# The second product of a fused recurrence and quantised FFN: six of eight token groups by seven quarter products instead of three

## The chip, the cores and the metric

The kernel runs on one core of one Trainium2 chip. The metric is the device time of one execution in microseconds (us). The median of three runs of the kernel before is 480.62 (480.49 to 481.61).

## What is computed

A recurrence of 2048 steps (two sequences, width 512) makes hidden states; they go through a feed-forward layer whose activations and weights are quantised, and the result is added to x. Cut to what matters here:

```python
def quant_linear(x, w, b):
    xq, s_in = quant_act_uint8(x)            # one scale for the whole tensor
    wq, s_w = quant_weight_int8_perchannel(w)
    bq = quant_bias_int32(b, s_in, s_w)
    return jnp.einsum('btd,fd->btf', xq, wq) + bq

states = scan(tanh(x @ Wx + b + h @ Wh))     # (2, 2048, 512)
h = relu(quant_linear(states, w1, b1))       # (2, 2048, 2048): the first product
y = x + quant_linear(h, w2, b2)              # (2, 2048, 512): the second product
```

The scale of h needs the maximum over all of h, so the second product starts when the whole first one is done.

## The kernel before

The 4096 tokens are cut into eight groups of 512 columns (GTOK). h of a group is 16 tiles of 128 rows x 512 in f32 (4 MB). Four groups' worth stay in SBUF (`keep`), the last one partly in PSUM, and three (5, 6, 7: `SPILLED`) are stored to DRAM and are fetched back in quarters of 1 MB, `fetch(0)` to `fetch(11)`, into places that other groups leave free.

**The second product** (TensorE's loop at line 1089) takes the groups in the order `ORDER`; the n-th entry is position n here. There are two ways to do a group.

*Plain* (`second_products`, line 1050): ScalarE and VectorE turn pairs of h tiles into 16-bit integers in a ring of eight tiles (`ring_pair`, lines 1374 and 1877); TensorE does 16 x 4 matmuls of 512 columns into banks 4 to 7 (line 1012); VectorE scales each output tile and adds it to x (`output`, line 1859), the fourth one with a scaling by ScalarE (`scale_output`, line 1399). TensorE waits for each pair of hidden tiles on its own.

*By quarters* (`products_by_quarters`, line 1068): rows, columns and the summed index are halved, and seven products of half size stand for eight (Strassen's scheme in Winograd's form). ScalarE makes all eight pairs of integers in place (`whole_pairs`, line 1390), VectorE makes four differences of their halves (`first_sums`, `second_sums`, lines 1908 and 1915), and TensorE does 7 x 16 matmuls of 256 columns (line 1062) into three banks: a "chain" bank that four products add up in, a plain one, and a third one. After each product VectorE scales the two half tiles of the bank and adds them to one quarter of x (`take`, line 1923); a product may go on in a bank only when the earlier content has been taken, and TensorE's first product waits until all eight pairs are made:

```python
pe.wait_ge(whole_made, (i + 1) * PAIRS)
if i > 0:
    pe.wait_ge(y_ready, Y_RING + (BY_QUARTERS[i - 1] + 1) * KT)
```

Before the change positions 2, 4 and 6 go by quarters (groups 0, 1 and 2, all kept) and 0, 1, 3, 5 and 7 plain (4, 3, 5, 6 and 7). So groups in banks 0 to 2 and in banks 4 to 7 take turns.

**The order of the transfers** is written out by hand on SyncE's queue (lines 597 to 614). The x tiles of a group lie in one of two buffers, `xb(n)`; GpSimd adds the second bias to them (line 654) and counts `xb_ready`. For each position SyncE stores its four output tiles (`store`, line 584, issued at line 587 when `y_ready` counts them), then loads the x tiles of position n + 2 into the same buffer (`load_again`, line 589, issued at line 594 once the four stores of n have landed), and then issues fetches (line 581), each behind waits for the place to be free:

```python
fetches = {0: (0, 1), 1: (2, 3, 4), 2: (5, 6, 7), 3: (8, 9), 4: (10, 11)}
for n in range(GROUPS):
    if n == 0:
        for k in fetches[0]:
            fetch(k)
    store(n)
    if n + 2 < GROUPS:
        load_again(n + 2)
    for k in fetches.get(n, ()) if n > 0 else ():
        fetch(k)
```

Fetches 0 and 1 wait until all pairs of position 0 have been read, 2 to 5 until those of position 1 have, 6 to 9 for seven quarter products (the first group by quarters), 10 and 11 for fourteen.

Of the kernel before, what the change touches and what calls it, by code (L numbers as in the profile page):

```python
# [9 lines left out]
F16 = mybir.dt.float16  # L10
U16 = mybir.dt.uint16
# [6 lines left out]
P = 128  # L18
BATCH, T, D, F = 2, 2048, 512, 2048
KT = D // P  # L20
# [27 lines left out]
GTOK = 512  # L48
# [37 lines left out]
LAST = 4  # L86
# [24 lines left out]
LAST_TURN = GROUPS - 1  # L111

SECOND_UNCHECKED = 2
ORDER = (LAST, 3, 0, 5, 1, 6, 2, 7)
BY_QUARTERS = (2, 4, 6)
PLAIN = (0, 1, 3, 5, 7)
HALF_F = FT // 2
CHAIN_BANK, PLAIN_BANK, OTHER_BANK = 0, 1, 2
TAKEN = 5
FIRST_BANK = (0, 1, 2, 3, 0, 1, 6, 4, 5, 2, 3, 0, 1, 6, 4, 5)  # L120
SCALE_ROW_BANK, SCALE_BANK = 0, 1
# [50 lines left out]
def rnn_ffn_program(nc, xT, h0T, wx, wh, bT, w1, b1T, w2, b2T, ident, yT):  # L172
    with ExitStack() as ctx:
# [12 lines left out]
        def part(at, words, dtype=F32):  # L186
            area = arena[:, at:at + words]
            return area if dtype == F32 else area.bitcast(dtype)
# [77 lines left out]
            return part(at, 2 * GTOK).rearrange("p (e t) -> p e t", e=2)  # L266


        def whole_ints(g, pair):
            return part(keep_at + g * keep_words + pair * GTOK, GTOK, U16).rearrange(  # L270
                "p (e t) -> p e t", e=2)

        def whole_part(g, c, t):
            half = part(keep_at + g * keep_words + c * HALF_F * GTOK // 2, HALF_F * GTOK // 2, F16)
            return half.rearrange("p (f t u) -> p f t u", f=HALF_F, t=2)[:, :, t, :]

        def whole_sum(g, m):
            at = keep_at + g * keep_words + keep_words // 2 + (m - 1) * HALF_F * HALF // 2
            return part(at, HALF_F * HALF // 2, F16).rearrange("p (f u) -> p f u", f=HALF_F)
        y_scaled = part((last_tiles + KT) * GTOK, GTOK)  # L280
        assert (last_tiles + KT + 1) * GTOK <= keep_at
        assert Q_SLOT[LAST] * KT * GTOK // 2 >= last_tiles * GTOK
# [222 lines left out]
        def _(sp):  # L505
# [61 lines left out]
            def fetch(k):  # L567
                s, n = k // QUARTERS, k % QUARTERS
                if k < 2:
                    sp.wait_ge(relu_ready, PAIRS - len(OWN))  # L570
                    sp.wait_ge(own_ready, len(OWN))
                elif k < 2 + QUARTERS:
                    sp.wait_ge(relu_ready, 2 * (PAIRS - len(OWN)))
                    sp.wait_ge(own_ready, 2 * len(OWN))
                else:

                    sp.wait_ge(quarter_made, 7 if k < 2 + 2 * QUARTERS else 14)
                sp.wait_ge(spilled[n], 16 * SPILL)
# [21 lines left out]
            sp.wait_ge(relu_ready, 1)  # L600
            sp.wait_ge(own_ready, 1)
            load_again(1)
            fetches = {0: (0, 1), 1: (2, 3, 4), 2: (5, 6, 7), 3: (8, 9), 4: (10, 11)}
            for n in range(GROUPS):
                if n == 0:
                    for k in fetches[0]:
                        fetch(k)
                store(n)
                if n + 2 < GROUPS:
                    load_again(n + 2)  # L610
                for k in fetches.get(n, ()) if n > 0 else ():
                    fetch(k)
            for d in range(KT):
                sp.wait_ge(y_stored[d], 16 * GROUPS)
# [44 lines left out]
        def _(pe):  # L659
# [399 lines left out]
            def quarter_product(at, weights, hidden_quarter, first=False):  # L1059
                for f in range(HALF_F):  # L1060
                    for j in range(2):
                        mm = nc.tensor.matmul(bank[:, at, j * HALF:(j + 1) * HALF],  # L1062
                                              weights[:, f, j * P:(j + 1) * P], hidden_quarter[:, f, :],
                                              start=(first and f == 0 and j == 0),
                                              stop=(f == HALF_F - 1), skip_group_check=True)
                mm.then_inc(quarter_made, 1)

            def products_by_quarters(i):
                g = ORDER[BY_QUARTERS[i]]
                pe.wait_ge(whole_made, (i + 1) * PAIRS)  # L1070
                if i > 0:
                    pe.wait_ge(y_ready, Y_RING + (BY_QUARTERS[i - 1] + 1) * KT)
                quarter_product(CHAIN_BANK, w2_part(0, 0), whole_part(g, 0, 0), first=True)
                quarter_product(PLAIN_BANK, w2_part(1, 0), whole_part(g, 1, 0), first=True)
                pe.wait_ge(w2_sums, 2)
                pe.wait_ge(whole_sums, 4 * i + 3)
                pe.wait_ge(quarter_taken, TAKEN * i + 1)
                quarter_product(CHAIN_BANK, w2_sum(1), whole_sum(g, 2))
                quarter_product(OTHER_BANK, w2_sum(0), whole_sum(g, 1), first=True)
                pe.wait_ge(w2_sums, 4)  # L1080
                pe.wait_ge(quarter_taken, TAKEN * i + 3)
                quarter_product(CHAIN_BANK, w2_sum(2), whole_sum(g, 3))
                pe.wait_ge(quarter_taken, TAKEN * i + 4)
                quarter_product(OTHER_BANK, w2_sum(3), whole_part(g, 1, 1))
                pe.wait_ge(whole_sums, 4 * i + 4)
                pe.wait_ge(quarter_taken, TAKEN * i + 5)
                quarter_product(CHAIN_BANK, w2_part(1, 1), whole_sum(g, 4))

            for n in range(GROUPS):
                if n in BY_QUARTERS:  # L1090
# [6 lines left out]
        def _(act):  # L1097
# [292 lines left out]
            def whole_pairs(i, first, end):  # L1390

                g = ORDER[BY_QUARTERS[i]]
                for pair in range(first, end):
                    if pair > 0:
                        act.wait_ge(whole_made, i * PAIRS + pair)
                    nc.scalar.activation(whole_ints(g, pair), keep[:, g, 2 * pair:2 * pair + 2, :],
                                         ACT.Relu, scale=s_hid_inv[:, 0:1]).then_inc(whole_made, 1)

            def scale_output(i):

                d = KT - 1
# [16 lines left out]
            whole_pairs(0, 6, 8)  # L1418
            ring_pair(1, 10)
            ring_pair(1, 14)  # L1420
            for i in range(len(BY_QUARTERS)):
                ring_pair(i + 2, 2)
                scale_output(i + 1)
                ring_pair(i + 2, 6)
                if i + 1 < len(BY_QUARTERS):
                    whole_pairs(i + 1, 0, PAIRS)
                ring_pair(i + 2, 10)
                ring_pair(i + 2, 14)


        @block.vector
        def _(dve):
# [475 lines left out]
            def first_sums(i):  # L1908

                g = ORDER[BY_QUARTERS[i]]  # L1910
                dve.wait_ge(whole_made, (i + 1) * PAIRS)
                difference(g, 1, whole_part(g, 0, 1), whole_part(g, 0, 0))
                difference(g, 3, whole_part(g, 1, 1), whole_part(g, 0, 1))

            def second_sums(i):

                g = ORDER[BY_QUARTERS[i]]
                dve.wait_ge(whole_sums, 4 * i + 1)
                difference(g, 2, whole_part(g, 1, 1), whole_sum(g, 1))
                dve.wait_ge(whole_sums, 4 * i + 3)  # L1920
                difference(g, 4, whole_part(g, 1, 0), whole_sum(g, 2))

            def take(i, made, r, t, at, done):
# [39 lines left out]
            first_sums(0)  # L1963
            second_sums(0)
            for i in range(len(BY_QUARTERS)):
                output(i + 1, range(KT))
                take(i, 1, 0, 0, CHAIN_BANK, quarter_taken)
                take(i, 2, 0, 0, PLAIN_BANK, quarter_taken)
                ring_pair(i + 2, OWN[0])
                take(i, 3, 0, 1, CHAIN_BANK, quarter_taken)  # L1970
                take(i, 4, 1, 1, OTHER_BANK, quarter_taken)
                ring_pair(i + 2, OWN[1])
                take(i, 5, 1, 1, CHAIN_BANK, quarter_taken)
                take(i, 6, 0, 1, OTHER_BANK, y_ready)
                take(i, 7, 1, 0, CHAIN_BANK, y_ready)
                ring_pair(i + 2, OWN[2])
                if i + 1 < len(BY_QUARTERS):
                    first_sums(i + 1)
                ring_pair(i + 2, OWN[3])
                if i + 1 < len(BY_QUARTERS):  # L1980
                    second_sums(i + 1)
            output(len(PLAIN) - 1, range(KT), last=True)


# [34 lines left out]
```

## Time and profile before

| | us |
|---|---|
| median of three runs | 480.62 |
| the profiled execution | 480.94 |
| its span, first to last instruction | 479.1 |
| the second product's first matmul | 369.69 |
| position 2 begins on TensorE | 397.52 |
| its last group begins on TensorE | 461.83 |

The profile is one execution; its times count from the first instruction of the span. PE is TensorE, DVE VectorE, ACT ScalarE, POOL GpSimd, SP SyncE; "q" behind an engine's name is its queue, which issues DMAs. "x" is a count of instructions, L a line of the kernel. Idle time and what ended it stand in brackets.

### The profile page before, as it was taken

How to read it: one execution, taken by the hardware profiler on the slowest of the kernel's cores; microseconds unless marked ns; L12 is line 12 of the kernel's file. 1: busy time of each engine (PE TensorE's matmuls, PEld its weight loads, DVE VectorE, ACT ScalarE, POOL GpSimd, SP SyncE). 2: the span in 40 equal slices, each digit the busy share in tenths (PEclk: the TensorE clock that was granted, in tenths of full speed). 3: DMA queues.
4: the chain of work that ended last, by engine and by line, in shares of the span. 5: the costliest groups of instructions: out<-in, count | busy, mean ns of one | idle time of the engine just before them, and what ended most of it. 6: DMA issues, size and time to landing. Idle time of an engine off the chain costs nothing.

```text
span 479.1 us, 8742 instructions
## 1 busy us (share of the span) xinstructions
PE 468.8 (98%) x3143; PEld 338.9 (71%) x3143; DVE 322.2 (67%) x525; ACT 247.0 (52%) x461; POOL 97.1 (20%) x69
## 2 busy tenths in 40 slices
PE   8999999999999999999989999999998999999997
PEld 3688888888999999999965444444443448576663
DVE  2789956368344445445588899988778797657642
ACT  0326454554333323323379788888885867265300
POOL 2833290300000000000000000000000875246532
PEclk9999999999999999999999999999999999999999
DMA  8984522200349000000000176720002667998883
GB/s 290 387 294 155 197 90 88 82 8 1 75 100 175 0 1 0 0 0 0 1 1 1 43 300 287 318 111 0 0 0 97 208 223 260 328 355 288 300 287 118
DMA packets 38174, 65.50 MB, mean 137 GB/s; under 512 B 19056, under 2 KB 19200, under 8 KB 34560
## 3 DMA queue, kind: packets, MB, share of 16 engines
q1 hardware_dynamic: 37472, 64.04, 38.9%
q10 hardware_dynamic: 576, 1.05, 0.6%
q8 instruction: 18, 0.29, 0.2%
q14 instruction: 12, 0.10, 0.1%
q0 software_dynamic: 96, 0.01, 0.0%
HBM read 39.93 MB, written 20.97 MB: 127 GB/s over the span
## 4 chain that ended last, share of the span: by engine, by line
PE 93%; DVE 3%; ACT 2%; DMA 1%; issue 1%; DVEq 0%; ACTq 0%
PE bank L881 21%; PE bank L678 18%; PE bank L1012 14%; PE bank L715 12%; PE bank L721 12%; PE bank L1062 8%; PE bank L705 3%; PE bank L763 3%; PE bank L741 1%; DMA arena<-x_t 1%; ACT arena L1245 1%; DVE slot_max L1621 1%; DVE arena L1615 1%; ACT arena L1251 0%; DVE arena L1873 0%
## 5 line engine op out<-in xcount | busy, mean ns | idle before, releaser
L654 POOL TENSOR_SCALAR arena<-arena,bq 128x512 f32<-128x512 f32 x32 | 56.2, 1773 | 316.8 <-DVEq L1950 275.8
L881 PE MATMUL bank<-arena,w_words 128*128 128x512 f16 (+1 forms) x512 | 112.5, 379 | 0.4 <-issue 0.4
L1251 ACT ACTIVATE arena<-bank,bq,s_bits 128x512 f32<-128x512 f32 (+1 forms) x126 | 90.2, 768 | 21.7 <-PE bank L881 16.0
L881 PEld LDWEIGHTS bank<-arena,w_words 128*128 128x128 f16 x512 | 49.5, 98 | 58.5 <-issue 0.9
L1833 DVE TENSOR_REDUCE hid_parts<-arena 128x1 f32<-128x1024 f32 x60 | 70.7, 1213 | 13.1 <-ACT arena L1251 12.8
L1012 PE MATMUL bank<-arena,w2t 128*128 128x512 f16 x320 | 69.8, 379 | 0.8 <-DVE arena L1896 0.8
L715 PE MATMUL bank<-arena 128*128 x512 | 63.5, 277 | 0.0
L721 PE MATMUL bank<-arena 128*128 x512 | 62.4, 275 | 0.0
L715 PEld LDWEIGHTS bank<-arena 128*128 128x128 f32 x512 | 59.7, 192 | 0.6 <-issue 0.4
L721 PEld LDWEIGHTS bank<-arena 128*128 128x128 f32 x512 | 59.7, 192 | 0.0
L1012 PEld LDWEIGHTS bank<-arena,w2t 128*128 128x128 f16 x320 | 31.1, 98 | 38.3 <-issue 1.3
L678 PE MATMUL bank<-arena,w_words 128*128 128x256 f32 x224 | 53.3, 382 | 0.0
L1570 DVE TENSOR_TENSOR bank<-bank,arena 128x128 f32<-128x128 f32 x80 | 24.0, 299 | 35.8 <-PE bank L721 26.9
L1219 ACT ACTIVATE arena<-bank 128x128 f32 (+1 forms) x80 | 22.2, 278 | 49.0 <-DVE bank L1570 46.6
L678 PEld LDWEIGHTS bank<-arena,w_words 128*128 128x128 f32 x224 | 41.6, 190 | 5.2
L1385 ACT ACTIVATE arena<-arena,s_hid_inv 128x1024 uint16<-128x1024 f32 x19 | 21.7, 1145 | 39.6 <-PE bank L1012 38.0
L678 PE MATMUL bank<-arena 128*128 128x256 f32 x168 | 40.2, 381 | 0.0
L1114 ACT ACTIVATE arena<-bank,b_sb 128x256 f32<-128x256 f32 x56 | 23.4, 468 | 29.9 <-PE bank L678 29.9
L678 PEld LDWEIGHTS bank<-arena 128*128 128x128 f32 x168 | 31.3, 190 | 4.4 <-issue 0.4
L1507 DVE TENSOR_TENSOR arena<-bank,arena 128x512 f32<-128x512 f32 x21 | 14.3, 690 | 25.6 <-PE bank L678 25.1
L1219 ACT ACTIVATE arena<-arena x48 | 14.9, 310 | 30.6 <-DVE arena L1563 26.6
L1563 DVE TENSOR_TENSOR arena<-bank,arena 128x128 f32 x48 | 14.0, 291 | 23.4 <-PE bank L721 22.9
(118 smaller groups left out, 491.0 us busy)
## 6 DMA issues: line engine op xcount, KB each, us to landing
spill<-arena SPq DMA_DIRECT2D x12, 1024.0 KB, 3.9
arena<-spill SPq DMA_DIRECT2D x12, 1024.0 KB, 8.2
arena<-w SPq DMA_DIRECT2D x8, 1024.0 KB, 5.1
arena<-x_t SPq DMA_DIRECT2D x32, 256.0 KB, 3.4
y_t<-arena SPq DMA_DIRECT2D x32, 256.0 KB, 5.8
arena<-x_t SPq DMA_DIRECT2D x7, 1024.0 KB, 9.3
arena<-x_t ACTq DMA_DIRECT2D x4, 256.0 KB, 5.8
arena<-wx SPq DMA_DIRECT2D x4, 256.0 KB, 5.3
```

The lines of the kernel that those rows point to most:

```text
L654: nc.gpsimd.tensor_scalar(xb(n)[:, d], xb(n)[:, d], bq2[:, d:d + 1], None, ALU.add).then_inc(xb_ready, 1)
L678: mm = nc.tensor.matmul(bank[:, at, j * HALF:(j + 1) * HALF], weights[:, k, j * P:(j + 1) * P], x_half[:, k, :], start=(first and j == 0 a ...
L715: nc.tensor.matmul(bank[:, at + j, 0:COLS], wh_sb[:, k, j * P:(j + 1) * P], state(k), start=(k == 0), stop=False)
L721: mm = nc.tensor.matmul(bank[:, at + j, 0:COLS], wh_sb[:, k, j * P:(j + 1) * P], state(k), start=False, stop=(k == KT - 1))
L881: return nc.tensor.matmul(bank[:, at, :], w1t[:, k, f * P:(f + 1) * P], states_in[:, k, :], start=(k == 0), stop=(k == KT - 1))
L1012: return nc.tensor.matmul(bank[:, 4 + d, :], w2t[:, f, d * P:(d + 1) * P], hq[:, f % HQ_RING, :], start=(f == 0), stop=(f == FT - 1))
L1062: mm = nc.tensor.matmul(bank[:, at, j * HALF:(j + 1) * HALF], weights[:, f, j * P:(j + 1) * P], hidden_quarter[:, f, :], start=(first and ...
L1114: nc.scalar.activation(out[:, :, j, :], bank[:, chain_bank(i), j * HALF:(j + 1) * HALF].rearrange("p (s c) -> p s c", c=COLS), ACT.Identit ...
L1219: nc.scalar.activation(dst(j), src(j), ACT.Tanh).then_inc(state_ready, 1)
L1251: return nc.scalar.activation(out[:, cols], bank[:, at, cols], ACT.Identity, bias=bq1[:, f:f + 1], scale=s1_bits[:, f:f + 1])
L1570: nc.vector.tensor_tensor(z, z, xw[:, s, j, :], ALU.add).then_inc(sum_ready, 1)
L1833: nc.vector.tensor_reduce(hid_parts[:, columns:columns + 1], source, AX_XY, ALU.max).then_inc(kept_seen, 1)
```

## The change

Positions 2 to 7 all go by quarters, first the kept groups (0, 1, 2), then the fetched ones (5, 6, 7); positions 0 and 1 stay plain. Consecutive groups use two sets of three banks, 0 to 2 and 4 to 6. The integers and differences of a group lie pair by pair: in the words of a pair of f32 tiles, first its two tiles of integers, then the same rows of two of the differences, so that a fetched group needs only its own places and no pair waits for the one before it. The differences are spread over the queue of VectorE between the takes, those of the next group among them. The fetches are spread anew. The core of the diff:

```diff
-ORDER = (LAST, 3, 0, 5, 1, 6, 2, 7)
-BY_QUARTERS = (2, 4, 6)
-PLAIN = (0, 1, 3, 5, 7)
+ORDER = (LAST, 3, 0, 1, 2, 5, 6, 7)
+BY_QUARTERS = (2, 3, 4, 5, 6, 7)
+PLAIN = (0, 1)
-CHAIN_BANK, PLAIN_BANK, OTHER_BANK = 0, 1, 2
+QUARTER_BANKS = ((0, 1, 2), (4, 5, 6))
...
+        def whole_half(g, c):
+            at = kept_at(g, c * HALF_F)
+            assert kept_at(g, c * HALF_F + QUARTERS) == at + quarter_words
+            return part(at, HALF_F * GTOK, F16).rearrange("p (a w e z) -> p a w e z", w=2, e=2, z=GTOK)
...
         def whole_part(g, c, t):
-            half = part(keep_at + g * keep_words + c * HALF_F * GTOK // 2, HALF_F * GTOK // 2, F16)
-            return half.rearrange("p (f t u) -> p f t u", f=HALF_F, t=2)[:, :, t, :]
+            return whole_half(g, c)[:, :, 0, :, t * HALF:(t + 1) * HALF]
 
         def whole_sum(g, m):
-            at = keep_at + g * keep_words + keep_words // 2 + (m - 1) * HALF_F * HALF // 2
-            return part(at, HALF_F * HALF // 2, F16).rearrange("p (f u) -> p f u", f=HALF_F)
+            held = whole_half(g, (m - 1) // 2)[:, :, 1, (m - 1) % 2, :]
+            return held.rearrange("p a (e u) -> p a e u", e=2)
...
-            fetches = {0: (0, 1), 1: (2, 3, 4), 2: (5, 6, 7), 3: (8, 9), 4: (10, 11)}
+            fetches = {0: (2, 3), 1: (4, 5), 2: (6, 7), 3: (8,), 4: (9, 10), 5: (11,)}
+            fetch(0)
+            fetch(1)
             for n in range(GROUPS):
-                if n == 0:
-                    for k in fetches[0]:
-                        fetch(k)
                 store(n)
                 if n + 2 < GROUPS:
                     load_again(n + 2)
-                for k in fetches.get(n, ()) if n > 0 else ():
+                for k in fetches.get(n, ()):
                     fetch(k)
...
             def products_by_quarters(i):
                 g = ORDER[BY_QUARTERS[i]]
                 pe.wait_ge(whole_made, (i + 1) * PAIRS)
-                if i > 0:
-                    pe.wait_ge(y_ready, Y_RING + (BY_QUARTERS[i - 1] + 1) * KT)
+                chain_at, plain_at, other_at = QUARTER_BANKS[i % 2]
+                if i == 1:
+                    pe.wait_ge(y_ready, Y_RING + (PLAIN[1] + 1) * KT)
+                elif i > 1:
+                    pe.wait_ge(y_ready, Y_RING + (BY_QUARTERS[i - 2] + 1) * KT)
...
                 for pair in range(first, end):
-                    if pair > 0:
-                        act.wait_ge(whole_made, i * PAIRS + pair)
-                    nc.scalar.activation(whole_ints(g, pair), keep[:, g, 2 * pair:2 * pair + 2, :],
+                    if g in SPILLED:
+                        act.wait_ge(fetched[2 * pair // QUARTERS], (SPILLED.index(g) + 1) * 16)
+                    nc.scalar.activation(whole_ints(g, pair), hidden_source(g, 2 * pair),
                                          ACT.Relu, scale=s_hid_inv[:, 0:1]).then_inc(whole_made, 1)
...
             for i in range(len(BY_QUARTERS)):
...
+                chain_at, plain_at, other_at = QUARTER_BANKS[i % 2]
+                more = i + 1 < len(BY_QUARTERS)
+                take(i, 1, 0, 0, chain_at, quarter_taken)
+                sum_3(i)
+                take(i, 2, 0, 0, plain_at, quarter_taken)
+                take(i, 3, 0, 1, chain_at, quarter_taken)
+                sum_4(i)
+                take(i, 4, 1, 1, other_at, quarter_taken)
+                take(i, 5, 1, 1, chain_at, quarter_taken)
+                if more:
+                    sum_1(i + 1)
+                take(i, 6, 0, 1, other_at, y_ready)
+                if more:
+                    sum_2(i + 1)
+                take(i, 7, 1, 0, chain_at, y_ready)
```

## Rows read from the trace of the kernel before

**Rows 1.** The page: TensorE's busy time and granted clock.

```profile
PE 468.8 (98%) x3143; PEld 338.9 (71%) x3143; DVE 322.2 (67%) x525; ACT 247.0 (52%) x461; POOL 97.1 (20%) x69
...
PEclk9999999999999999999999999999999999999999
```

**Rows 2.** Chain that ended last, in order, 360 to 480: start, us, what.

```profile
369.69 27.83 PE bank L1012 x128
397.52 12.23 PE bank L1062 x112
409.75 13.81 PE bank L1012 x64
...
461.83 11.88 PE bank L1012 x55
```

**Rows 3.** SyncE's own timeline, 350 to 480: start, us, line, what.

```profile
378.14 0.80 SPq L581 DMA_DIRECT2D arena<-spill  x2
382.62 3.27 SPq L587 DMA_DIRECT2D y_t<-arena  x4
...
399.44 2.59 SPq L594 DMA_DIRECT2D arena<-x_t  x4
402.15 1.33 SPq L581 DMA_DIRECT2D arena<-spill  x3
...
432.06 2.20 SPq L594 DMA_DIRECT2D arena<-x_t  x4
...
445.48 2.27 SPq L594 DMA_DIRECT2D arena<-x_t  x4
447.86 0.84 SPq L581 DMA_DIRECT2D arena<-spill  x2
...
460.33 2.19 SPq L594 DMA_DIRECT2D arena<-x_t  x4
462.57 14.32 SPq L587 DMA_DIRECT2D y_t<-arena  x8
```

**Rows 4.** Issue to landing of those begun at 378.6, 382.6, 402.2, 447.9, 462.6.

```profile
arena<-spill SPq DMA_DIRECT2D x1, 1024.0 KB, 7.3
...
y_t<-arena SPq DMA_DIRECT2D x1, 256.0 KB, 3.9
...
arena<-spill SPq DMA_DIRECT2D x1, 1024.0 KB, 6.7
...
arena<-spill SPq DMA_DIRECT2D x1, 1024.0 KB, 7.8
...
y_t<-arena SPq DMA_DIRECT2D x1, 256.0 KB, 4.5
```

**Rows 5.** Busy times by stretch; at the end granted clock, DMA share, GB/s.

```profile
382.00:384.00 2.00, 2.00 (x11) 0.81 (x10) 2.00 (x4) 0.29 (x1) 2.00 (x2) 1.00 0.99 414
...
432.00:434.00 2.00, 2.00 (x21) 1.79 (x20) 1.00 (x3) 1.94 (x3) 0.00 (x0) 1.00 0.59 172
```

**Rows 6.** ScalarE's timeline, 366 to 480.

```profile
394.17 1.15 ACT L1385 ACTIVATE arena<-arena,s_hid_inv 128x1024 uint16<-128x1024 f32 x1 [2.37 <-PE bank L1012]
```

**Rows 7.** VectorE's timeline, 366 to 480.

```profile
409.79 0.88 DVE L1933 SCALAR_TENSOR_TENSOR arena<-bank,s_bits,arena 128x256 f32<-128x256 f32 x2 [0.87 <-PE bank L1062]
...
412.25 2.35 DVE L1906 TENSOR_TENSOR arena<-arena 128x2048 f16<-128x2048 f16 x2
...
438.73 2.75 DVE L1906 TENSOR_TENSOR arena<-arena 128x2048 f16<-128x2048 f16 x2
...
473.81 2.72 DVE L1873 SCALAR_TENSOR_TENSOR arena<-bank,s_bits,arena 128x512 f32<-128x512 f32 x4 [5.94 <-PE bank L1012]
```

**Rows 8.** GpSimd's timeline, 366 to 480.

```profile
435.16 7.89 POOL L654 TENSOR_SCALAR arena<-arena,bq 128x512 f32<-128x512 f32 x4 [10.37 <-DMA arena<-x_t]
448.62 6.51 POOL L654 TENSOR_SCALAR arena<-arena,bq 128x512 f32<-128x512 f32 x4 [5.57 <-DMA arena<-x_t]
```

**Rows 9.** TensorE's timeline, 0 to 16.

```profile
1.36 3.15 PE L668 MATMUL bank<-arena 128*128 128x512 bf16 x7 [1.36 <-DVE arena L1438]
```

More of the change, by code:

```diff
@@ L266, in fetched_pair, with kept_at @@
             return part(at, 2 * GTOK).rearrange("p (e t) -> p e t", e=2)
+        def kept_at(g, f):
+            if g in SPILLED:
+                return places[SPILLED.index(g) * QUARTERS + f // QUARTERS] + f % QUARTERS * GTOK
+            return keep_at + g * keep_words + f * GTOK
+        def whole_half(g, c):
+            at = kept_at(g, c * HALF_F)
+            assert kept_at(g, c * HALF_F + QUARTERS) == at + quarter_words
+            return part(at, HALF_F * GTOK, F16).rearrange("p (a w e z) -> p a w e z", w=2, e=2, z=GTOK)
         def whole_ints(g, pair):
-            return part(keep_at + g * keep_words + pair * GTOK, GTOK, U16).rearrange(
-                "p (e t) -> p e t", e=2)
+            return part(kept_at(g, 2 * pair), GTOK, U16).rearrange("p (e t) -> p e t", e=2)
         def whole_part(g, c, t):
-            half = part(keep_at + g * keep_words + c * HALF_F * GTOK // 2, HALF_F * GTOK // 2, F16)
-            return half.rearrange("p (f t u) -> p f t u", f=HALF_F, t=2)[:, :, t, :]
+            return whole_half(g, c)[:, :, 0, :, t * HALF:(t + 1) * HALF]
         def whole_sum(g, m):
-            at = keep_at + g * keep_words + keep_words // 2 + (m - 1) * HALF_F * HALF // 2
-            return part(at, HALF_F * HALF // 2, F16).rearrange("p (f u) -> p f u", f=HALF_F)
+            held = whole_half(g, (m - 1) // 2)[:, :, 1, (m - 1) % 2, :]
+            return held.rearrange("p a (e u) -> p a e u", e=2)
         y_scaled = part((last_tiles + KT) * GTOK, GTOK)
@@ L1062, in quarter_product @@
                         mm = nc.tensor.matmul(bank[:, at, j * HALF:(j + 1) * HALF],
-                                              weights[:, f, j * P:(j + 1) * P], hidden_quarter[:, f, :],
+                                              weights[:, f, j * P:(j + 1) * P],
+                                              hidden_quarter[:, f // 2, f % 2, :],
                                               start=(first and f == 0 and j == 0),
@@ L1070, in products_by_quarters @@
                 pe.wait_ge(whole_made, (i + 1) * PAIRS)
-                if i > 0:
-                    pe.wait_ge(y_ready, Y_RING + (BY_QUARTERS[i - 1] + 1) * KT)
-                quarter_product(CHAIN_BANK, w2_part(0, 0), whole_part(g, 0, 0), first=True)
-                quarter_product(PLAIN_BANK, w2_part(1, 0), whole_part(g, 1, 0), first=True)
-                pe.wait_ge(w2_sums, 2)
+                chain_at, plain_at, other_at = QUARTER_BANKS[i % 2]
[3 more added lines that the diff above has]
+                    pe.wait_ge(y_ready, Y_RING + (BY_QUARTERS[i - 2] + 1) * KT)
+                quarter_product(chain_at, w2_part(0, 0), whole_part(g, 0, 0), first=True)
+                quarter_product(plain_at, w2_part(1, 0), whole_part(g, 1, 0), first=True)
+                pe.wait_ge(w2_sums, 2)
+                pe.wait_ge(whole_sums, 4 * i + 2)
+                pe.wait_ge(quarter_taken, TAKEN * i + 1)
+                quarter_product(chain_at, w2_sum(1), whole_sum(g, 2))
+                quarter_product(other_at, w2_sum(0), whole_sum(g, 1), first=True)
+                pe.wait_ge(w2_sums, 4)
                 pe.wait_ge(whole_sums, 4 * i + 3)
[L1077 to L1080, printed above, removed]
                 pe.wait_ge(quarter_taken, TAKEN * i + 3)
-                quarter_product(CHAIN_BANK, w2_sum(2), whole_sum(g, 3))
+                quarter_product(chain_at, w2_sum(2), whole_sum(g, 3))
                 pe.wait_ge(quarter_taken, TAKEN * i + 4)
-                quarter_product(OTHER_BANK, w2_sum(3), whole_part(g, 1, 1))
+                quarter_product(other_at, w2_sum(3), whole_part(g, 1, 1))
                 pe.wait_ge(whole_sums, 4 * i + 4)
                 pe.wait_ge(quarter_taken, TAKEN * i + 5)
-                quarter_product(CHAIN_BANK, w2_part(1, 1), whole_sum(g, 4))
+                quarter_product(chain_at, w2_part(1, 1), whole_sum(g, 4))
             for n in range(GROUPS):
@@ L1393, in whole_pairs @@
                 for pair in range(first, end):
-                    if pair > 0:
-                        act.wait_ge(whole_made, i * PAIRS + pair)
-                    nc.scalar.activation(whole_ints(g, pair), keep[:, g, 2 * pair:2 * pair + 2, :],
+                    if g in SPILLED:
+                        act.wait_ge(fetched[2 * pair // QUARTERS], (SPILLED.index(g) + 1) * 16)
+                    nc.scalar.activation(whole_ints(g, pair), hidden_source(g, 2 * pair),
                                          ACT.Relu, scale=s_hid_inv[:, 0:1]).then_inc(whole_made, 1)
@@ L1420, in _ @@
             ring_pair(1, 14)
[L1421 to L1428, printed above, removed]
+            whole_pairs(1, 0, 2)
+            scale_output(1)
+            whole_pairs(1, 2, PAIRS)
+            for i in range(2, len(BY_QUARTERS)):
+                whole_pairs(i, 0, PAIRS)
         @block.vector
@@ L1906, in difference, with sum_1, sum_2, sum_3 @@
                 nc.vector.tensor_tensor(whole_sum(g, m), a, b, ALU.subtract).then_inc(whole_sums, 1)
-            def first_sums(i):
+            def sum_1(i):
+                g = ORDER[BY_QUARTERS[i]]
+                dve.wait_ge(whole_made, i * PAIRS + PAIRS // 2)
+                difference(g, 1, whole_part(g, 0, 1), whole_part(g, 0, 0))
+            def sum_2(i):
                 g = ORDER[BY_QUARTERS[i]]
                 dve.wait_ge(whole_made, (i + 1) * PAIRS)
[L1912 to L1917, printed above, removed]
                 dve.wait_ge(whole_sums, 4 * i + 1)
                 difference(g, 2, whole_part(g, 1, 1), whole_sum(g, 1))
-                dve.wait_ge(whole_sums, 4 * i + 3)
+            def sum_3(i):
+                g = ORDER[BY_QUARTERS[i]]
+                difference(g, 3, whole_part(g, 1, 1), whole_part(g, 0, 1))
+            def sum_4(i):
+                g = ORDER[BY_QUARTERS[i]]
+                dve.wait_ge(whole_sums, 4 * i + 2)
                 difference(g, 4, whole_part(g, 1, 0), whole_sum(g, 2))
@@ L1962, in _ @@
             ring_pair(1, OWN[3])
-            first_sums(0)
-            second_sums(0)
+            sum_1(0)
+            sum_2(0)
+            output(1, range(KT))
             for i in range(len(BY_QUARTERS)):
[L1966 to L1982, printed above, removed]
+                chain_at, plain_at, other_at = QUARTER_BANKS[i % 2]
[13 more added lines that the diff above has]
+                take(i, 7, 1, 0, chain_at, y_ready)
 def kernel(**inputs):
```

## The prediction

> **What bounds the kernel now.** The page's busy times come first: PE works 468.8 us, 98% of the span of 479.1 [rows 1]. The chain of waits over the last 120 us says where [rows 2]: from 369.69 on every piece is PE's, two plain groups of together 27.83, then in turn a group by quarters (12.23) and a plain one (13.81), with nothing between them. The last plain group ends at 461.83 + 13.81 = 475.64, and the span 3.5 us later, with the last scaled tile and its store. So in this stage PE is the bound, and a plain group turned into quarters is worth 13.81 - 12.23 = 1.58 us.
>
> The third view is SyncE's own timeline [rows 3]; there the reader is to see a cycle that is about as long as a group. The x tiles of position n + 2 (a position is a place in ORDER, from 0) land in the buffer of position n, so line 594 waits for the stores of n. The fetches of line 581 are issued behind that load, and the next stores (line 587) queue behind the fetches. The loads begin at 399.44, 432.06, 445.48 and 460.33. The two cycles with two fetches each took 13.42 and 14.85; PE's mean group is 13.02. The landings [rows 4] show the queue: a first fetch behind a load lands 402.15 + 6.7 - 399.44 = 9.4 to 447.86 + 7.8 - 445.48 = 10.2 us after that load began; a load with no fetch behind it is followed by a landed store after 462.57 + 4.5 - 460.33 = 6.7. While fetches alone run, the DMA engines are 0.99 busy and move 414 GB/s; where the cycle turns from store to load it is 0.59 and 172 [rows 5]. Before the change this costs nothing, since the last fetch went out in the cycle that began at 445.48, and its tiles are used from 461.83 on, pair by pair. The spare time is small.
>
> **The change, part by part.** *PE.* Positions 3, 5 and 7 go from plain to quarters: 3 x 1.58 = 4.74 us less. Position 2 still begins at 397.52, as nothing ahead of it on PE changes, so positions 3 to 7 could begin at 409.75, 421.98, 434.21, 446.44 and 458.67. The second set of banks costs nothing: position 3 waits for the outputs of position 1, and each later one for those two before it, a whole group earlier.
>
> *SyncE.* The number of transfers is the same, 12 fetches, 32 loads and 32 stores, but their order is not. Three fetches used to go behind the loads of positions 3 and 4 and two behind those of 5 and 6; now two go ahead of the stores of position 1, two each behind the loads of 3 and 4, one behind 5, two behind 6, and the last one behind the load of position 7, which waits for the stores of position 5. Position 7 was plain and took its hidden tiles pair by pair; by quarters it begins only when all eight pairs are scaled. So the last fetch is now on the path. I add it up.
>
> Fetches 2 and 3 wait for ScalarE's last pair of position 1, 394.17 + 1.15 = 395.32 [rows 6], and are issued at 395.4, with the stores of position 1 behind them. Two fetches alone, begun at 378.14, were over at about 378.6 + 7.3 = 385.9 (their issue ends at 378.94, and one takes 0.4), and the store behind them at 382.62 + 3.9 = 386.5 [rows 3, 4]: 8.4 us. So the load of position 3 begins at 395.4 + 8.4 = 403.8, 4.4 later than before. From there the cycles run as the rows have them: 14.1 (the mean of 13.42 and 14.85) with two fetches, and with one fetch midway between 6.7 and 14.1, 10.4. The loads begin at 403.8, 417.9, 432.0, 442.4 and, for position 7, 456.5. The stores that these cycles wait for are made in good time (position 5's outputs by about 449). The last fetch is the first behind its load, 9.8 (the middle of 9.4 and 10.2): landed at 466.3. ScalarE then has two pairs left, 2 x 1.15 [rows 6], and with 0.1 for the semaphores position 7 begins at 468.7 instead of 458.67. Its 12.23 end at 480.9, and with the tail of 3.5 the span at 484.4.
>
> The tail stays: now the last two stores instead of one wait for the last sums, but a half tile takes 0.44 (0.88 for two), against 0.68 (2.72 for four) for a whole one [rows 7], so the last store is issued about 0.9 after PE's end, as before.
>
> *POOL.* The same 32 additions, each group's behind its load: they begin 448.62 - 445.48 = 3.1 after it and take 1.6 each (6.51 / 4), or 2.0 (7.89 / 4) [rows 8]. For position 5 the second is done at 432.0 + 3.1 + 3.3 = 438.4, and the first half tiles are added by 438.9, while PE would want them at 434.21 + 2 x 1.75 = 437.7. That stall of about 1.2 us costs nothing at the end, as position 7 waits for the fetch anyway; if the fetch came early, it would count in full. Positions 3, 4 and 6 have the tiles in time (410.2, 424.3 and 448.8).
>
> *ScalarE.* Eight pairs a group make 8 x 1.15 = 9.2 of 12.23 us, and it runs a group ahead; nothing waits for it but at position 7. The two output scalings that go lay beside PE.
>
> *VectorE.* A group by quarters has seven additions of two half tiles, 7 x 0.88, and four differences. Two took 2.35 or 2.75 [rows 7], so four cost 4.7 to 5.5: 10.9 to 11.7 of 12.23. That fits, but only while the difference keeps its time of 1.2 to 1.4, and its result now lies in rows of pairs instead of one run. If it fell to one element per step, the rows give its price: a whole tile of 512 takes 0.68 and a half one 0.44, so 256 elements take 0.24 and 2048 take 0.44 + 7 x 0.24 = 2.1; a group would then need 6.2 + 8.5 = 14.7 on VectorE, and that would be the bound. I take the first value: the type, the unit step and the runs of 256 are those of the inputs now. The Trainium skill (VectorE: DVE Perf Modes, "Side-by-side: where the cycles go for N=2048 bf16") has 1224 ns for such a two-input instruction when both 16-bit halves of a word are used and 2293 ns when they are not; the rows agree with the first. By its condition (16-bit, step one) the new layout keeps the fast mode.
>
> *The wait itself.* No row shows PE idle for the 468.7 - 459.9 = 8.8 us that position 7 would wait. The granted clock reads 9 in every slice, 90% or more [rows 1], yet the seven opening products, after PE had done nothing, took 3.15 us, 0.45 each [rows 9], against 13.81 / 64 = 0.216 for the same width: half the pace. So the wait may cost more than its length. The bounds are nothing, and the whole group at 0.45 for 0.216, 12.23 x 1.08 = 13.3. I take what the opening lost, 3.15 - 7 x 0.216 = 1.6, since it is the only row of PE starting from rest. The Trainium skill (TensorE: Matmul & The Clock Gate, "Part 1: The HAM clock gate") says that an idle array is clocked at 1.2 GHz and a busy one at 2.4. By that rule the time is 487.9, without it 486.3.
>
> **Sum.** The span at 484.4 + 1.6 = 486.0; the profiled execution took 480.94, 1.84 more than its span, so 487.9. Its time is 0.3 us above the median of the runs, 480.62; I leave that as it is.
>
> **Rivals.** *The transfers catch up (not slower).* Place: SyncE's queue between 395.4 and the last fetch, which has ten fetches, five loads and five stores of 1 MB ahead of and with it, 21 MB. At the 414 GB/s of the fetches alone this takes 51 us, and it is landed at 446: nothing waits, and the time is 480.94 - 4.74 = 476.2. It decides once the fetch lands before 458.67 + 4.74 - 2.4 = 461.0, 5.3 earlier than my sum. For it: the gaps at the turn of the cycle. Against it: the change leaves the wait of load for store as it was, and even with cycles of 13.42 the fetch lands at 463.5.
>
> *The clock keeps its level.* As the forecast, without the 1.6: 486.3. For it: the granted clock never moves in this trace. Against it: the opening products.
>
> *VectorE becomes the bound.* Each difference at 2.1: 397.52 + 6 x 14.7 = 485.7, and with 3.5 and 1.84 the time is 491.1; the wait for the fetch is over by then. For it: the new layout is in no row. Against it: nothing else about the difference changes.
>
> **How the numbers follow.** About 0.3% is what a measurement here can tell from no change. The late fetch gets 0.80, two thirds of it with the slow start and one third without; VectorE's bound 0.05; the transfers catching up so far that it is faster by over 0.3%, 0.10; a fetch near the even point, 0.05. So faster 0.10, same 0.05, slower 0.85. The short end of the late fetch: cycles of 13.42, a fetch of 9.4 and no clock loss give 483.5. The long end: cycles of 14.85, 10.2 and twice the opening's loss, 492.5. I let the range begin at 482.5, for a cycle a little shorter than any in the rows.
>
> **What would show it.** In the profile after: the six groups' matmuls at 1.58 less each; on SyncE the loads of position 3 at about 404 and of position 7 at about 456, and the last fetch alone behind it; ScalarE idle before its last two pairs, released by a fetch; one long idle time of PE before the last group, then matmuls at the lower pace or not; VectorE's differences at 1.2 to 1.4. I am wrong if PE runs through to the end (the cycles are shorter than any row), if VectorE's differences are near 2.1, or if the last group waits for x tiles instead of for hidden ones.

## The result and the profile after

The changed kernel takes 488.82 us (median of four runs, 487.85 to 489.75) against 480.56 before: a ratio of 1.0163, 95% interval 1.0138 to 1.0188. It is slower, by 1.4 to 1.9%. The profiled execution took 489.75, its span 487.8. Medians are of all runs of a kernel, while the ratios and intervals leave out the few runs of a slower state (one each of runs 3 and 11, two of run 8) and are not quotients of the medians, from which they differ by up to 0.3%.

TensorE and its clock on the page, to be read against [rows 1]:

```profile
PE 466.2 (96%) x3287; PEld 353.6 (72%) x3287; DVE 333.7 (68%) x555; ACT 255.8 (52%) x471; POOL 96.6 (20%) x69
...
PEclk9999999999999999999999999999999999999959
```

TensorE has less to do (466.2 for 468.8), the span is 8.7 longer, and one slice near the end has a 5 in the row of the granted clock. The chain of waits, which was TensorE's alone in [rows 2], now runs through the transfers (start, us, what):

```profile
431.56 2.70 DMA arena<-x_t
...
434.34 3.78 POOL arena L661 x2
...
438.14 0.49 DVE arena L1947
...
438.77 20.80 PE bank L1069 x190
459.57 8.34 DMA arena<-spill
...
467.93 1.15 ACT arena L1408
...
470.17 13.95 PE bank L1069 x112
```

Position 7 begins at 470.17, after the last fetch (issued at 459.57, landed at 467.91) and the two pairs that ScalarE makes of it; its 112 matmuls take 13.95 instead of 12.23. Of the 1.72 between them, 1.54 lies in the first two of its seven products, 32 matmuls that take 3.66 elsewhere; the rest is that behind a wait the first matmul no longer overlaps the end of the group before (by 0.16 in the kernel before, 397.36 for 397.52):

```profile
470.17 5.20 PE L1069 MATMUL bank<-arena,w2t 128*128 128x256 f16 x32 [10.28 <-ACT arena L1408]
```

TensorE's waits, longest first (us in total, times, longest):

```profile
PE bank L1069 <- ACT arena L1408: 10.3, 1, 10.3
PE bank L1019 <- DVE arena L1905: 0.8, 1, 0.8
PE bank L1069 <- DVE arena L1947: 0.6, 1, 0.6
```

The first is the wait for the last fetch, by way of ScalarE; the second was there before; the third is that of position 5 for x tiles. SyncE's own timeline, to be read against [rows 3] (L589 fetches, L595 stores, L602 loads of x tiles):

```profile
392.29 0.80 SPq L589 DMA_DIRECT2D arena<-spill  x2
396.93 2.94 SPq L595 DMA_DIRECT2D y_t<-arena  x4
402.74 2.20 SPq L602 DMA_DIRECT2D arena<-x_t  x4
...
417.10 2.20 SPq L602 DMA_DIRECT2D arena<-x_t  x4
...
431.56 2.20 SPq L602 DMA_DIRECT2D arena<-x_t  x4
433.87 0.36 SPq L589 DMA_DIRECT2D arena<-spill  x1
...
442.64 2.59 SPq L602 DMA_DIRECT2D arena<-x_t  x4
...
457.19 2.27 SPq L602 DMA_DIRECT2D arena<-x_t  x4
459.57 0.36 SPq L589 DMA_DIRECT2D arena<-spill  x1
```

The cycles take 14.36 and 14.46 with two fetches, 11.08 with one, 14.55 with two. The last fetch stands behind the load at 457.19, though its place had been free since position 3 was done; the chain above, which lets it follow a piece of TensorE's, does not show this. Busy times by stretch, columns as in [rows 5]:

```profile
392.00:468.00 76.00, 67.28 (x588) 57.28 (x586) 53.51 (x92) 41.08 (x41) 39.51 (x24) 0.97 0.83 284
...
464.00:466.00 2.00, 0.00 (x0) 0.00 (x0) 0.00 (x0) 0.00 (x0) 1.90 (x2) 0.50 0.87 317
...
472.00:474.00 2.00, 2.00 (x14) 1.50 (x13) 0.50 (x2) 0.00 (x0) 0.00 (x0) 0.66 0.69 258
474.00:476.00 2.00, 2.00 (x21) 1.79 (x19) 2.00 (x5) 0.00 (x0) 0.00 (x0) 1.00 0.01 4
```

While TensorE waits, the granted clock goes to 0.50, the lower level of 1.2 GHz; the last group starts at that level, and from 474 on it is 1.00 again. From the issue of fetch 2 to the landing of the last one the transfers move 284 GB/s on average.

From these rows the 8.81 us between the two profiled executions add up: three groups by quarters save 4.74; the wait for the fetch costs 10.28, the slow start 13.95 - 12.23 = 1.72, the wait of position 5 0.61 (without it the wait for the fetch would have been that much longer); position 2 begins 0.3 later (397.82), and the rest, 0.6, lies in the tail (3.7 for 3.5), in the time outside the span (1.95 for 1.84) and between groups.

### The profile page after: what moved, and what is told of

The parts are those of the page before. It is cut to its first block and busy times, and to the rows that moved or that the text cites. A ratio compares the mean times of both kernels' runs of the same rounds, so it can differ in the third digit from the quotient of the medians.

```text
span 487.8 us, 9068 instructions
## 1 busy us (share of the span) xinstructions
PE 466.2 (96%) x3287; PEld 353.6 (72%) x3287; DVE 333.7 (68%) x555; ACT 255.8 (52%) x471; POOL 96.6 (20%) x69
## 5 line engine op out<-in xcount | busy, mean ns | idle before, releaser
L888 PEld LDWEIGHTS bank<-arena,w_words 128*128 128x128 f16 x512 | 49.6, 98 | 58.9 <-issue 1.3
L1408 ACT ACTIVATE arena<-arena,s_hid_inv 128x1024 uint16<-128x1024 f32 x48 | 51.2, 1138 | 31.2 <-DMA arena<-spill 31.2
L722 PEld LDWEIGHTS bank<-arena 128*128 128x128 f32 x512 | 59.7, 192 | 0.6 <-issue 0.4
L728 PEld LDWEIGHTS bank<-arena 128*128 128x128 f32 x512 | 59.7, 192 | 0.0
L1947 DVE SCALAR_TENSOR_TENSOR arena<-bank,s_bits,arena 128x256 f32<-128x256 f32 x84 | 36.8, 478 | 14.4 <-PE bank L1069 12.6
L1069 PE MATMUL bank<-arena,w2t 128*128 128x256 f16 x288 | 34.3, 280 | 10.3 <-ACT arena L1408 10.3
L1069 PE MATMUL bank<-arena,w_words 128*128 128x256 f16 x384 | 42.9, 273 | 0.6 <-DVE arena L1947 0.6
L1069 PEld LDWEIGHTS bank<-arena,w_words 128*128 128x128 f16 x384 | 37.5, 98 | 5.2 <-issue 0.9
L1069 PEld LDWEIGHTS bank<-arena,w2t 128*128 128x128 f16 x288 | 28.9, 101 | 14.8 <-ACT arena L1408 10.6
L1915 DVE TENSOR_TENSOR arena<-arena 128x2048 f16<-128x2048 f16 x24 | 29.6, 1235 | 11.0 <-ACT arena L1408 10.9
```

Source lines behind the costliest of these rows:

```text
L722: nc.tensor.matmul(bank[:, at + j, 0:COLS], wh_sb[:, k, j * P:(j + 1) * P], state(k), start=(k == 0), stop=False)
L728: mm = nc.tensor.matmul(bank[:, at + j, 0:COLS], wh_sb[:, k, j * P:(j + 1) * P], state(k), start=False, stop=(k == KT - 1))
L888: return nc.tensor.matmul(bank[:, at, :], w1t[:, k, f * P:(f + 1) * P], states_in[:, k, :], start=(k == 0), stop=(k == KT - 1))
L1408: nc.scalar.activation(whole_ints(g, pair), hidden_source(g, 2 * pair), ACT.Relu, scale=s_hid_inv[:, 0:1]).then_inc(whole_made, 1)
L1947: added = nc.vector.scalar_tensor_tensor(out=block, in0=bank[:, at, j * HALF:(j + 1) * HALF], scalar=s2_bits[:, d:d + 1], in1=block, op0=A ...
```

## The experiments

All are the changed kernel but for the edit; "..." marks what a diff leaves out. The pace of the transfers differs by a few us between sets of runs (the load for position 7 began at 457.2 in the profile of the changed kernel, at 453.7 in run 9, the same kernel), so ratios to the kernel before, measured beside each, are compared.

**1. The last fetch left out.** The last two pairs of group 7 are scaled from what lies in the fetch's place.

```diff
-... 4: (9, 10), 5: (11,)}
+... 4: (9, 10)}
...
-                    if g in SPILLED:
+                    if g == SPILLED[-1] and pair >= 6:
+                        act.wait_ge(quarter_made, 14)
+                    elif g in SPILLED:
```

> The last fetch is left out, and the last two pairs of group 7 are scaled from what lies in that place, so a quarter of that group's hidden tiles is wrong. Theory (the last group waits for the last fetch): TensorE's wait before position 7 falls from 10.3 us to about 1, as the last two pairs now follow those of the fetch before (made by 458.8, so 461), and the first two quarter products take 3.6 instead of 5.2; 488.8 - 9.2 - 1.7 = 477.9. Rival (the group waits for its x tiles or for VectorE, and the fetch only ends last): the wait stays at 6 or more, 485 or more.

Measured 476.11, ratio 0.9901 (0.9863 to 0.9939). In TensorE's timeline positions 6 and 7 join without a wait, at full pace:

```profile
449.02 7.15 PE L1069 MATMUL bank<-arena,w_words 128*128 128x256 f16 x64
456.00 5.40 PE L1069 MATMUL bank<-arena,w2t 128*128 128x256 f16 x48
461.24 7.15 PE L1069 MATMUL bank<-arena,w_words 128*128 128x256 f16 x64
```

The 48 matmuls from 456.00 are the last product of position 6 and the first two of position 7. So the one fetch is the cause of the wait and of the slow start, and what TensorE saves comes out in full when it is away: 0.99% of 481.07 is 4.8 us (2.9 to 6.6 by the interval), against 4.74, and from the start of position 2 to the end of the last group TensorE's timeline has 73.5 us (396.62 to 470.14) where the kernel before has 78.3 (397.36 to 475.65). The expected wait of about 1 us did not come, as the fetch before was earlier here too: ScalarE began on its pairs at 452.1 instead of 456.6. This run also has 1 MB less to move; run 3 has not.

**2. TensorE kept busy in the wait.**

```diff
+                if i == len(BY_QUARTERS) - 1:
+                    keep_going(42)
                 pe.wait_ge(whole_made, (i + 1) * PAIRS)
```

> The same as the changed kernel, with 42 products of 512 columns into a bank that nothing reads, ahead of TensorE's wait for group 7 (42 x 0.216 = 9.1 of the 10.3 us of the wait). Theory (the wait costs more than its length, since TensorE comes out of it at half its clock): the granted clock stays at 1.00, the last group takes 12.2 instead of 13.95, and the time is 488.8 - 1.7 = 487.1. Rival (the 1.7 us in the last group come from VectorE's late takes or from the weights): 13.95 stays, 488.8.

Measured 485.68, ratio 1.0094 (1.0065 to 1.0122). TensorE's timeline:

```profile
457.65 9.23 PE L675 MATMUL bank<-w2t 128*128 128x512 f16 x42
466.71 3.66 PE L1069 MATMUL bank<-arena,w2t 128*128 128x256 f16 x32
```

The first two products take 3.66, where they took 5.20, and no slice has a lower clock: VectorE and the weights are the same, so the loss hung on the idle time. The time fell by more than the loss, but here the load for position 7 also began at 452.0 instead of 457.2 (1.3 of it because the stage began earlier); runs 9 and 10 put the two side by side.

**3. Only the last fetch ahead of its load.**

```diff
-... 4: (9, 10), 5: (11,)}
+... 4: (9, 10)}
...
                 store(n)
+                if n == 5:
+                    fetch(11)
                 if n + 2 < GROUPS:
```

> Only the last fetch moves: it is issued behind the stores of position 5, ahead of the load of x tiles for position 7, so that it no longer waits for those stores to land. Theory (the order on SyncE's queue makes the fetch late, not the bytes): it is issued at about 450 instead of 459.6, lands behind the stores at 459.5 to 462 instead of 467.9, position 7 begins at 462 to 464.5, the wait is 2 to 4.5 us; with or without the slow clock 480.0 to 483.0. Rival (the DMA engines have no time to spare, so what the fetch gains the x tiles lose): the first take of position 7 waits for GpSimd and x tiles, 485 or more.

Measured 479.36, just under the range that was expected, ratio 0.9952 (0.9924 to 0.9981), single runs from 476.5 to 483.9. In the profiled one the fetch was issued at 448.72, 6.3 ahead of the load at 455.04, and the wait was 4.1, as its pairs could be begun at 460.5 instead of 467.9:

```profile
462.71 5.12 PE L1071 MATMUL bank<-arena,w2t 128*128 128x256 f16 x32 [4.10 <-ACT arena L1410]
```

One line moved turns a loss into a gain: the order made the fetch late, not the bytes. The two products behind the wait again take 5.12. The profiled execution (482.18) is not typical. Four of the ten have a mean granted clock of 0.995 or 0.996 and took 481.4 to 483.9, this one among them; the six at 0.999 or 1.000 took 476.5 to 480.1. That TensorE waited less in those six is likely, but none of them was profiled.

**4. Position 7 plain again.** Groups 0, 1, 2, 5 and 6 stay by quarters, the ring pairs and outputs of group 7 come back.

```diff
-BY_QUARTERS = (2, 3, 4, 5, 6, 7)
-PLAIN = (0, 1)
+BY_QUARTERS = (2, 3, 4, 5, 6)
+PLAIN = (0, 1, 7)
...
```

> Position 7 goes back to a plain group, positions 2 to 6 stay by quarters. Theory (what makes the late fetch dear is that a group by quarters begins only with all eight pairs): the fetch still lands at about 467.9, but its pairs are first used 12 x 0.86 us into the group, at 470.2, so TensorE does not wait; 459.9 + 13.8 + 3.7 + 2.0 = 479.4, about 1 us under the kernel before. Rival (two sets of banks, or five groups by quarters in a row, cost time by themselves): 481 or more, without a wait for a fetch.

Measured 477.51, ratio 0.9912 (0.9885 to 0.9939): faster than both kernels, and 1.9 under the forecast of 479.4; of this 0.6 is the wait of position 5, which is not there in this trace. ScalarE's last pair is begun as late as 466.62, and TensorE does not wait for it:

```profile
456.97 1.91 PE L1069 MATMUL bank<-arena,w2t 128*128 128x256 f16 x16
458.71 13.98 PE L1019 MATMUL bank<-arena,w2t 128*128 128x512 f16 x64
```

The late fetch costs nothing where the pairs are wanted one by one.

**5. Fetches ahead of the loads from position 1 on.**

```diff
                 store(n)
+                if n > 0:
+                    for k in fetches.get(n, ()):
+                        fetch(k)
                 if n + 2 < GROUPS:
                     load_again(n + 2)
...
```

> All groups as in the changed kernel; from position 1 on the fetches are issued ahead of the load of x tiles, so that they follow the stores without waiting for them to land, and the queue stays full while stores end. Theory (order, not bytes): the last fetch is issued at about 449 and landed by about 455, position 7 begins at 459 to 461 with a wait under 1.5 us, the clock stays at 1.00, and the x tiles come up to 3 us later than before, still in time: 475.5 to 478. Rival (bytes bound the stretch): the loads of x tiles end as late as the fetches gain, TensorE waits for takes at positions 4 to 7, 480 or more.

Measured 477.66, ratio 0.9924 (0.9907 to 0.9941). SyncE issues the last fetch at 448.91, ahead of the load:

```profile
446.07 2.73 SPq L595 DMA_DIRECT2D y_t<-arena  x4
448.91 0.38 SPq L589 DMA_DIRECT2D arena<-spill  x1
449.40 2.52 SPq L602 DMA_DIRECT2D arena<-x_t  x4
```

It lands 6.1 later, at 455.0. The busy times from fetch 2 to there:

```profile
391.60:455.00 63.40, 62.12 (x542) 52.78 (x541) 49.61 (x85) 40.55 (x40) 32.28 (x20) 1.00 0.91 323
```

Up to the landing of the last fetch 20.5 MB move in 63.4 us, at 323 GB/s, where the changed kernel moves 21.6 MB in 76, at 284. Of the rival a little is true: two waits of 0.6 to 0.7 for takes whose x tiles came late.

**6. Both of these.**

> Both edits: position 7 plain, and the fetches ahead of the loads from position 1 on. Theory: in the fourth run nothing waited any more, so the order has nothing left to give, and the plain group keeps its 1.6 us: the same as with the plain group alone, 477 to 478. Rival (the order shortens other waits too, of takes for x tiles): under 476.5.

Neither forecast came true. Measured 479.55, ratio 0.9965 (0.9952 to 0.9977), slower than run 4 alone. TensorE's waits:

```profile
PE bank L1073 <- DVE arena L1953: 1.8, 3, 0.6
```

Three waits of 0.6 for takes, and VectorE's takes there wait for GpSimd, that is for x tiles that now stand behind fetches. With a plain last group there was no wait for the order to remove, and it made new ones.

**7. One set of banks**, on run 4.

```diff
-QUARTER_BANKS = ((0, 1, 2), (4, 5, 6))
+QUARTER_BANKS = ((0, 1, 2), (0, 1, 2))
...
-                elif i > 1:
-                    pe.wait_ge(y_ready, Y_RING + (BY_QUARTERS[i - 2] + 1) * KT)
+                if i > 0:
+                    pe.wait_ge(y_ready, Y_RING + (BY_QUARTERS[i - 1] + 1) * KT)
```

> As the fourth run (position 7 plain), but the five groups by quarters in a row share banks 0 to 2, so each waits for the last takes of the one before it. Theory (the second set is what lets groups by quarters stand in a row): the last take ends 1.7 us after its group, so positions 3 to 6 begin 1.7 later each, 4 x 1.7 = 6.8: 477.5 + 6.8 = 484.3. Rival (the first product can follow the last but one closely, as the takes are short): under 1 us a group, 481 or less.

Measured 483.31, ratio 1.0048 (1.0029 to 1.0067). TensorE's waits:

```profile
PE bank L1069 <- DVE arena L1947: 5.6, 4, 1.4
```

Four waits of 1.4, and 5.8 us more than run 4. The second set is what lets groups by quarters stand in a row without a wait.

**8. The first product waits for four pairs only.**

```diff
-                pe.wait_ge(whole_made, (i + 1) * PAIRS)
+                pe.wait_ge(whole_made, i * PAIRS + PAIRS // 2)
...
+                pe.wait_ge(whole_made, (i + 1) * PAIRS)
                 quarter_product(plain_at, w2_part(1, 0), whole_part(g, 1, 0), first=True)
```

> The changed kernel, but a group's first quarter product waits for the four pairs that it reads, and only the second one for all eight. Theory: the last fetch lands when it did, 2.3 us later TensorE goes on with the second product, so of the late fetch only one product, 1.75 us, is taken off: 488.8 - 1.75 = 487.0, with 8.5 us of wait after the first product and the slow clock behind it. Rival (what is late is the first pairs too): nothing, 488.8.

Measured 485.07, ratio 1.0055 (1.0030 to 1.0080), single runs from 481.3 on. The profile has the first product ahead of a wait of 7.76; how much that gives could not be read without the changed kernel beside it. So three kernels were run side by side.

**9 to 11. The changed kernel, run 2's and run 8's, on one chip.**

> The changed kernel itself, as the common control of this chip, since the second and eighth runs were taken on chips where the transfers ran faster (the load for position 7 began at 452.0 and 455.0 where the changed kernel had 457.2). Theory: its time follows the landing of the last fetch, so on this chip it is 484 to 489. Rival (the time is the same on any chip): 488.8 within 1.

> The second run's kernel (42 idle products in the wait before group 7) beside the control. Theory: 1.7 us under the control, with the last group at 12.2 instead of 13.9. Rival (the second run was faster by faster transfers alone): within 0.5 of the control.

> The eighth run's kernel (the first product waits for four pairs only) beside the control. Theory: one quarter product of 1.75 us taken off the wait, the slow clock stays: 1.5 to 2 under the control. Rival (a product and the clock's loss together): 3 or more under it.

| | median | ratio to before (95%) |
|---|---|---|
| the changed kernel | 488.29 (484.24 to 490.13) | 1.0136 (1.0100 to 1.0172) |
| busy in the wait | 485.34 | 1.0094 (1.0061 to 1.0127) |
| first product for four pairs | 485.04 | 1.0076 (1.0050 to 1.0101) |

The medians are 3.0 and 3.3 lower, the ratios 0.4 and 0.6% lower with intervals that overlap, so the times hardly tell either from the changed kernel, and do not tell the expected 1.7 and 1.75 from somewhat more (the 3.3 would fit run 11's rival). The changed kernel's own 488.29 fits both of its forecasts. What is plain stands in TensorE's timelines. The changed kernel's last group:

```profile
467.33 6.05 PE L1069 MATMUL bank<-arena,w2t 128*128 128x256 f16 x32 [8.59 <-ACT arena L1408]
473.22 7.15 PE L1069 MATMUL bank<-arena,w_words 128*128 128x256 f16 x64
```

With TensorE busy in the wait:

```profile
469.18 3.66 PE L1069 MATMUL bank<-arena,w2t 128*128 128x256 f16 x32
```

Here the slow start cost 6.05 - 3.66 = 2.4, and it is gone with the idle time; the 42 products ended 1.6 after the pairs were made (467.6), which takes back part of the gain; in this execution the stage also began 1.5 later (398.99 for 397.44). With the first product ahead:

```profile
467.73 3.59 PE L1069 MATMUL bank<-arena,w2t 128*128 128x256 f16 x16 [7.90 <-ACT arena L1409]
471.11 8.18 PE L1069 MATMUL bank<-arena,w_words 128*128 128x256 f16 x64
```

One product ahead of the wait did not keep the clock up: the second takes 3.59, twice its 1.75, and the 64 matmuls behind it 8.18 for 7.15.

**12. A mixed order.** As run 5, but behind the stores of positions 1 and 4 only one fetch goes ahead of the load.

```diff
+                ahead = {2: (6, 7), 1: (4,), 3: (8,), 4: (9,), 5: (11,)}.get(n, ())
+                for k in ahead:
+                    fetch(k)
...
                 for k in fetches.get(n, ()):
-                    fetch(k)
+                    if k not in ahead:
+                        fetch(k)
```

> As the fifth run (fetches ahead of the loads), but behind the stores of positions 1 and 4 only the first of the two fetches goes ahead of the load and the second behind it. Theory (the two waits of 0.6 that were left in the fifth run are for x tiles that stand behind two fetches): x tiles come 2 us earlier there, no wait is left, 1.3 less than the fifth run: a ratio to the kernel before of 0.990 instead of 0.9924. Rival (the later fetches then make the last group late): a wait for the last pairs, 0.993 or more.

Measured 478.00, ratio 0.9920 (0.9895 to 0.9945): not told apart from run 5 or run 4. The profiled execution is the longest of the six (480.7) and the only one with a mean granted clock below 1.000 (0.996); the others took 476.2 to 479.2. It shows neither the clean run of the theory nor the rival's wait for the last pairs. Position 4 waits for x tiles:

```profile
427.83 8.81 PE L1073 MATMUL bank<-arena,w_words 128*128 128x256 f16 x64 [2.31 <-DVE arena L1951]
```

and its busy times show the clock behind it:

```profile
428.00:430.00 2.00, 2.00 (x14) 1.51 (x13) 1.70 (x3) 1.49 (x2) 2.00 (x2) 0.63 0.94 337
430.00:432.00 2.00, 2.00 (x11) 1.44 (x10) 1.17 (x3) 0.84 (x1) 0.48 (x2) 0.52 0.79 280
```

The 64 matmuls take 8.81 instead of 7.15. In this execution the waits did not go away; whether they did in the other five is not shown. GpSimd began on position 4's x tiles at 424.1, in run 5 at 421.4, though the load began within 0.6 of it; that the fetch put behind the load of position 3 pushed them back is likely, but was not tried by itself.

## Why the prediction was right, and where its steps were not

The forecast for the profiled execution was 487.9, and it took 489.75. Of the 1.85, 1.5 is the later start of position 7 (470.17 for 468.7); the slow start, the tail and the time outside the span add 0.1 to 0.2 each.

*TensorE's gain* came as summed: the timelines of run 1 and of the kernel before differ by 4.8, for 4.74.

*The late fetch* was the cause, as forecast: run 1 takes it away, run 3 moves it, run 4 makes it harmless. It landed at 467.9 for 466.3.

*The start of the chain of transfers was read from the wrong row.* The pair at 394.17 [rows 6] belongs to position 3, then plain. ScalarE's timeline of the kernel before has position 1's last pair one line earlier:

```profile
390.65 1.15 ACT L1385 ACTIVATE arena<-arena,s_hid_inv 128x1024 uint16<-128x1024 f32 x1 [1.96 <-PE bank L1012]
394.17 1.15 ACT L1385 ACTIVATE arena<-arena,s_hid_inv 128x1024 uint16<-128x1024 f32 x1 [2.37 <-PE bank L1012]
```

So fetches 2 and 3 went out at 392.29, not 395.4. A second miss hid this one. The second fetch landed 9.3 after its issue, at 402.0, where [rows 4] had 7.3, and the load behind began 10.45 after the first issue instead of 8.4, at 402.74. The transfers of this stretch are two fetches and four stores, as in [rows 3], so why they took longer stays open; in runs 1 to 4 and 7 to 11, with the same order here, the stretch takes 9.2 to 9.6. That the two misses, 3.1 early and 2.05 late, left only 1.06 of 403.8 was luck.

*The cycles* were the terms sized a little short: 14.36, 14.46 and 14.55 for 14.1, 11.08 for 10.4, and the last fetch landed 10.7 behind its load for 9.8. Together 1.75 and 0.9, less the 1.06: the 1.6 by which it was late. They scatter: in run 9's profile of the same kernel the cycles are 14.46, 13.37, 11.23 and 13.22, and the fetch lands 11.3 behind its load.

*The slow start* cost 1.72 in the profiled execution for 1.6 (1.54 of it in the first two products), and 2.4 in the first two products of another. The granted clock at 0.50 shows the lower level, and the seven opening products of [rows 9] were a fair price for it; the rival in which the clock keeps its level did not come. The Trainium skill (TensorE: Matmul & The Clock Gate, "Part 1: The HAM clock gate") has 1.2 GHz for an idle array. The trace agrees, with 0.50 while TensorE waits.

*Position 5's wait* for x tiles was 0.61 for 1.2 and cost nothing at the end, as said. *The tail* was 3.7 for 3.5.

*VectorE* did not become the bound. The difference in its new layout, in VectorE's timeline of the changed kernel, takes 1.22 (24 of them have a mean of 1.235):

```profile
457.23 1.22 DVE L1915 TENSOR_TENSOR arena<-arena 128x2048 f16<-128x2048 f16 x1
```

This is the 1224 ns of the Trainium skill (VectorE: DVE Perf Modes, "Side-by-side: where the cycles go for N=2048 bf16") for packed 16-bit data of step one.

*The rival of the transfers that catch up* named the right place, and the order decided it: with the waits of loads for stores left ahead of the fetches it did not happen; with the fetches ahead (run 5) the last one landed at 455.0, before the 461.0 from which it was to decide, and the kernel was 0.76% faster than before.

## What to carry to other kernels

When a stage's bound is made faster, add up every queue that feeds it, transfer by transfer, over the whole stage: here a TensorE that was 4.7 us faster and a last group that wanted all its pairs at once brought the last of twelve fetches onto the path. Issue what is free to go ahead of what waits for a landing; a transfer behind such a wait inherits it. But what goes ahead delays what stands behind it: run 6 was 2.0 us slower than run 4, with three waits for x tiles. Before all inputs of a step are asked for at once, ask which came one by one until now: leaving the last group plain, or the fetches ahead of the loads, made the change 0.8 to 0.9% faster than the kernel before.

## What the runs showed of the hardware that was not expected

A wait of 2.31 us in a stretch that was otherwise busy was followed by granted clocks of 0.63 and 0.52 (run 12), and 64 matmuls took 8.81 for 7.15; the kernels with waits of 0.6 only (runs 5 and 6) ran their groups at full pace. And the changed kernel scatters more: beside each other, its six executions spread over 5.9 us and 17 of the kernel before over 3.2, while the six of run 5, whose last fetch comes in time, spread over 1.0. That its end hangs on a chain of transfers would explain this, but was not tried by itself.
